# The last store of a fused MoE and FFN kernel, split by rows over two DMA queues

## What was changed

The last half group's store of 128 rows becomes two stores of 64 rows. SyncE issues the one of rows 0 to 63. ScalarE, after its last activation, waits for the same count of `out_done` and issues that of rows 64 to 127 on its own queue. SyncE's final wait counts one store more.

```diff
@@ block.sync
             sp.wait_ge(out_done, GROUPS)
             sp.dma_start(out[:, LAST[0]], x_raw[:, LAST[0]]).then_inc(stored, 16)
             sp.wait_ge(out_done, GROUPS + 1)
-            sp.dma_start(out[:, LAST[1]], x_raw[:, LAST[1]]).then_inc(stored, 16)
-            sp.wait_ge(stored, 16 * (GROUPS + 1))
+            sp.dma_start(out[0:64, LAST[1]], x_raw[0:64, LAST[1]]).then_inc(stored, 16)
+            sp.wait_ge(stored, 16 * (GROUPS + 2))
@@ block.scalar
+            def last_store():
+
+                act.wait_ge(out_done, GROUPS + 1)
+                act.dma_start(out[64:128, LAST[1]], x_raw[64:128, LAST[1]]).then_inc(stored, 16)
@@
             relus(3, 3)
+            last_store()
```

## What the kernel has to compute

```python
x = x + _L0_ffn_ref(_L0_cond_ref(x, cond_64, ...), ...)

# _L0_cond_ref
topk_w, topk_idx = jax.lax.top_k(scores, K)
gp = _leaky(jnp.einsum('th,ehm->etm', x, w_gate))
up = jnp.einsum('th,ehm->etm', x, w_up)
y_all = jnp.einsum('etm,emh->eth', gp * up, w_down)
y = (y_sel * topk_w[..., None]).sum(1).reshape(b, s, h)
p = _leaky(hidden_states @ sw_gate) * (hidden_states @ sw_up) @ sw_down
y = y + p

# _L0_ffn_ref
h = jax.nn.relu(jnp.einsum('nd,ebd->neb', xf, w1b) + b1b[None])
y = jnp.einsum('neb,ebd,ne->nd', h, w2b, mask)
y = y + b2[None, :]
```

## Baseline

| | |
|---|---|
| time, median of 3 | 83.68 us (83.67 to 83.98) |
| the profiled execution | 83.69 us, span 81.6 us |
| TensorE, busy share of the span | 95% |
| VectorE, ScalarE, GpSimd | 79%, 70%, 53% |
| share of the chain that ended last | TensorE 88%, DMA 5%, VectorE 1%, ScalarE 1% |

### Its profile

How to read it: one execution, slowest core, us unless ns; L and a number is a source line. 1 busy time by engine, 2 the same in 40 slices (tenths; PEclk the granted TensorE clock), 3 DMA queues, 4 the chain that set the end, 5 groups by cost and what they waited for, 6 DMA issues and landing times.

```text
span 81.6 us, 1278 instructions
## 1 busy us (share of the span) xinstructions
PE 77.4 (95%) x338; PEld 62.0 (76%) x338; DVE 64.1 (79%) x215; ACT 56.8 (70%) x129; POOL 43.1 (53%) x49
## 2 busy tenths in 40 slices
PE   4999999999999999999999999999999999999960
PEld 4747878878788687888887788888888888888950
DVE  0019498999999889999789968897998929995950
ACT  0656999999988777588799962899945693555600
POOL 7508879079998907699999693692230000000000
PEclk9999999999999999999999999999999999999999
DMA  0799960000000000000000000000003000300303
GB/s 15 169 346 383 404 242 4 0 0 4 0 8 0 4 0 0 0 0 0 0 0 0 0 0 0 8 0 4 0 0 129 0 0 0 129 0 0 137 0 129
DMA packets 2742, 4.31 MB, mean 53 GB/s; under 512 B 432, under 2 KB 1328, under 8 KB 2736
## 3 DMA queue, kind: packets, MB, share of 16 engines
q1 hardware_dynamic: 2160, 3.80, 13.1%
q10 hardware_dynamic: 576, 0.43, 1.7%
HBM read 3.19 MB, written 1.05 MB: 52 GB/s over the span
## 4 chain that ended last, share of the span: by engine, by line
PE 88%; DMA 5%; DVE 1%; ACT 1%; issue 0%
PE bank L931 15%; PE bank L933 15%; PE bank L932 15%; PE bank L1011 6%; PE bank L1017 6%; PE bank L1012 6%; DMA x_raw<-x_t 5%; PE bank L1054 4%; PE bank L1071 3%; PE bank L1065 3%; PE bank L1066 3%; PE bank L961 2%; PE bank L944 1%; PE bank L1082 1%; PE bank L1083 1%; DVE x_raw L647 1%
## 5 line engine op out<-in xcount | busy, mean ns | idle before, releaser
L238 POOL TENSOR_TENSOR h_lo<-h,h_hi 128x512 fp32r<-128x512 f32 x19 | 24.2, 1294 | 7.1 <-ACT h_hi L366 7.0
L357 ACT ACTIVATE act_g<-bank 128x512 f32<-128x512 f32 x20 | 11.9, 597 | 3.9 <-PE bank L933 3.0
L931 PE MATMUL bank<-x_hi,win_hi 128*128 128x512 f32 x36 | 14.4, 401 | 0.1
L933 PE MATMUL bank<-x_lo,win_hi 128*128 128x512 f32 x36 | 14.1, 390 | 0.0
L932 PE MATMUL bank<-x_hi,win_lo 128*128 128x512 f32 x36 | 14.0, 390 | 0.0
L366 ACT ACTIVATE h_hi<-h 128x512 fp32r<-128x512 f32 x20 | 12.1, 627 | 0.8 <-DVE h L628 0.7
L394 ACT ACTIVATE r_hi<-bank 128x512 fp32r<-128x512 f32 x16 | 9.2, 593 | 3.7 <-PE bank L1054 3.6
L620 DVE TENSOR_TENSOR gu<-bank,act_g 128x512 f32<-128x512 f32 x16 | 10.8, 677 | 0.9 <-issue 0.4
L628 DVE TENSOR_TENSOR h<-bank,gu 128x512 f32<-128x512 f32 x16 | 10.6, 683 | 0.7 <-PE bank L1002 0.6
L637 DVE SCALAR_TENSOR_TENSOR r_lo<-bank,r_hi 128x512 fp32r<-128x512 f32 x16 | 10.5, 678 | 0.1
L931 PEld LDWEIGHTS bank<-x_hi,win_hi 128*128 128x128 f32 x36 | 6.8, 188 | 2.6 <-issue 1.2
(11 more groups left out here) (122 smaller groups left out, 159.8 us busy)
## 6 DMA issues: line engine op xcount, KB each, us to landing
x_raw<-x_t SPq DMA_DIRECT2D x4, 256.0 KB, 6.4
out<-x_raw SPq DMA_DIRECT2D x3, 256.0 KB, 2.3
sel_sb<-select SPq DMA_DIRECT2D x1, 576.0 KB, 6.8
w_raw<-w_t SPq DMA_DIRECT2D x2, 256.0 KB, 7.5
win_raw<-w_in ACTq DMA_DIRECT2D x3, 128.0 KB, 4.7
wdn_raw<-w_down SPq DMA_DIRECT2D x1, 320.0 KB, 7.4
win_raw<-w_in SPq DMA_DIRECT2D x2, 128.0 KB, 4.4
out<-x_raw SPq DMA_DIRECT2D x2, 128.0 KB, 1.9
```

The costliest lines, as they stand in the source:

```text
L238: p.tensor_tensor(h_lo[g % 2][:, c, :], h[g % 2][:, c, :], h_hi[g % 2][:, c, :].bitcast(f32), ALU.subtract).then_inc(h_lo_ready, 1)
L357: a.activation(act_g[:, c, :], g_bank(g, c)[:, :], ACT.Prelu, alpha=LEAK).then_inc(gate_ready, 1)
L931: t_.matmul(dst, w_hi, m_hi, start=True, stop=False)
L933: return t_.matmul(dst, w_hi, m_lo, start=False, stop=stop)
```

## On the chip

Change in run time: +0.58%.

| | before | after |
|---|---|---|
| time, median | 83.68 us (83.46 to 83.98, 6 runs) | 84.14 us (84.06 to 84.32, 6 runs) |
| ratio, 95% interval | | 1.0058 (1.0040 to 1.0077) |
| the profiled execution, span | 83.69 us, 81.6 us | 84.06 us, 81.9 us |

The change made the kernel slower by 0.46 us by the medians, 0.49 us by the ratio. The page after has the same busy times on every engine to within 0.4%, so the difference lies in the tail. These are the lines of the timeline after (start, us, engine, line) that answer to the earlier trace rows.

A forecast was written before the change was run, and what follows sets the result against it. The prediction took the end to be one small transfer, the last store's 1.9 us to landing. Its terms summed to -0.2 to +0.1 us, likeliest near -0.03 us of 83.68 us: 83.65 us, range 83.40 to 83.95 us.

The forecast's parts named there:

- The waits ahead of the data and behind it stay: Last store's 1.9 us to landing: 0.7 to 0.8 us ahead of the data and 0.6 us behind it, both unchanged.
- A half of the bytes is worth up to 0.2 us if a queue's own pace matters: Last store's data: half the rows save up to half of the 0.4 us between 256 KB and 128 KB stores.
- The bytes get no more room from a second queue, and the two issues run side by side: Last store's data: both halves share 16 engines already full at 338 GB/s, issues run together; gain 0.
- ScalarE's issue is up to 0.1 us slower than SyncE's: Issue of ScalarE's half: median 0.45 us in its loads against 0.33 us on SyncE, up to 0.1 us later.
- Slower if ScalarE's queue, unused since 2 us, starts late: 84.18 us: Last landing: ScalarE's store starts late and interleaves badly, an extra 0.5 us; chance of over 0.5% slower 0.08.

## Review

### Why the prediction was wrong

The time was forecast as unchanged, 83.65 us in a range of 83.40 to 83.95 us, and came out at 84.14 us (83.68 us before, ratio 1.0058). **The main cause is the form of the halves: a store of 64 rows is slower from issue to landing than one of 128 rows with the same bytes, and that makes up 0.3 to 0.4 us of the loss of 0.49 us.** Long rows are not the reason, since the whole store has rows of 1 KB too. Four variants of the last store show it, each as a difference from the kernel before (ratio less one, times that kernel's median):

| last store | one half alone (64 KB, the other not stored) | both halves, side by side on two queues |
|---|---|---|
| halves of 128 rows x 512 B | -0.19 us | +0.13 us |
| halves of 64 rows x 1 KB | +0.18 us | +0.49 us (the change) |

Read down a column, the form of 64 rows costs 0.36 to 0.37 us, with a partner or without one. Read along a row, the second half costs 0.31 to 0.32 us, in either form. With the whole store as the start: half the bytes take 0.19 us off, the second half puts 0.32 us on, the form puts 0.36 us on: 0.49 us.

That the differences agree to 0.01 us is luck, as by the 95% intervals each entry is good to 0.08 to 0.16 us. The traces give a second measure: the time from VectorE's end to the span's end, one execution of each kernel, less the 2.32 us of the kernel before. Row by row it is -0.17 and +0.10 us, then +0.13 and +0.47 us. By it the form costs 0.30 us alone and 0.37 us with a partner, and the second half 0.27 and 0.34 us. The landings say the same: 1.73 and 2.03 us for a half alone, 2.00 and 2.36 us for the later of two.

Point by point:

- *The waits ahead of the data and behind it stay.* This step failed, in the wait ahead. From the issue to the first data it was 0.83 to 0.84 us for a store of 128 rows, whole or half as long; for 64 rows it was 1.18 us alone and 1.17 us in the change. 0.19 to 0.20 us of the difference shows as a longer issue, 0.53 us against 0.33 us; the other 0.14 us or so lie between the issue's end and the first data. The wait behind the data did not grow: alone, it was 0.40 us for 64 rows and 0.54 us for 128 rows of half the length. (The prediction's 0.7 to 0.8 us ahead of the data go by a stretch from 79.9 us that still held the data of the store before; the last store's own data starts at 80.10 us.) The prediction took the issue of 64 rows to cost no more than one of 128, from rows that held only stores of 128 rows.
- *A half of the bytes is worth up to 0.2 us if a queue's own pace matters.* The size was right for one half alone: 128 rows of 512 B with the other half left out landed in 1.7 us, not 1.9 us, and the kernel took 0.19 us less. It was not kept when the other half was stored too.
- *The bytes get no more room from a second queue, and the two issues run side by side.* No time was gained, as forecast, but the prediction priced the bytes at 338 GB/s with the engines full, and in the change engines as full (a share of 1.05) moved 236 GB/s: a packet of 1 KB was slower too, as shown below. The issues do run side by side, the data for the most part does not. Issued at the same moment on two queues, 128 rows each, they took 0.33 and 0.37 us, but ScalarE's half landed in 2.0 us and SyncE's in 1.8 us. In the change the first data of ScalarE's half came only after 80.6 us, some 1.45 us after its issue and behind SyncE's; its landing took 2.4 us, and 2.0 us when its issue was put 0.46 us behind SyncE's. Want of room does not explain that start: between 80.3 and 80.5 us the DMA engines were only 34% and 76% busy. So the split gives no overlap of the part ahead of the data that could pay for the second store: even in the good form it is slower than one store, ratio 1.0015 (1.0005 to 1.0024).
- *ScalarE's issue is up to 0.1 us slower than SyncE's.* That came from its loads. For the whole store of 128 rows ScalarE's issue took 0.35 us against 0.33 us on SyncE, and for 64 rows 0.53 to 0.55 us against 0.53 us.
- *Slower if ScalarE's queue, unused since 2 us, starts late: 84.18 us.* The time, which went with the outcome that was given a chance of 0.08, is near the measured one by luck. ScalarE's half did land late, but not because its queue had been unused: with the whole store on ScalarE the kernel took 83.67 us and the store landed in 1.9 us.

The Trainium skill's page "DMA: Bandwidth & Descriptors", in "Issuing engines are not separate DMA queues", says that DMAs started by different engines run on the same 16 DMA engines, and that starting them on several saves only the issuing time. By that rule a split gains next to nothing. The runs agree: the split by columns (two halves of 128 rows, side by side) gained nothing and cost 0.13 us.

Could the 64 rows run on fewer DMA engines? The lines of the run that stored only 64 rows (80.4 to 81.2 us; the queue line is packets, MB, share of 16 engines) speak against it:

```profile
DMA packets 80, 0.07 MB, mean 82 GB/s; under 512 B 16, under 2 KB 80, under 8 KB 80
...
q1 hardware_dynamic: 80, 0.07, 34.0%
```

There are 64 packets of data and 16 small ones. The Trainium skill's page "DMA: Bandwidth & Descriptors", in "Why a DMA increments its semaphore by 16 and not by 1", says that each DMA engine in use posts one increment. It also says that a transfer gets the largest number of engines up to 16 that divides the slowest dimension of both its sides; for 64 rows that makes 16. The 16 small packets agree.

The packets themselves were slower. The share of 34.0% over 0.8 us of 16 engines is 4.4 us for the 80 packets. This is the same line of the kernel before for its last store (80.1 to 80.8 us):

```profile
q1 hardware_dynamic: 147, 0.13, 56.2%
```

That is 6.3 us for 147 packets, all but three of them the last store's. A small packet takes 9 ns in the trace, so a packet of 1 KB took about 66 ns in the store of 64 rows and 47 ns in that of 128. The data of the 64 rows alone flowed for 0.45 us, and that of 128 rows of 512 B for 0.35 us. Put together, against 128 rows of 512 B alone, the first data came 0.34 us later, the data took 0.09 us longer and the wait behind it was 0.14 us shorter, which is about the 0.30 us by which the landing was later.

What stays open is why the 64 rows take longer to issue and to start, and why their packets are slower. The Trainium skill's page "Perfetto Trace Analysis", in "DMA Instruction — HWDGE (DVE, Sync)", counts a wait for the shared generator of descriptors into the issue's recorded time. That wait can't be the reason here, since the issue took 0.53 us with no other beside it. Other row counts, and 64 rows of another length, weren't tried.

### What to carry to other kernels

At the end of a kernel, price a smaller store by one of the same form: here 64 rows of 1 KB took 2.0 us from issue to landing, 128 rows of 512 B 1.7 us, and 128 rows of 1 KB 1.9 us. Splitting a last store of 128 KB over two queues did not pay in either form: ScalarE's half landed 0.2 to 0.3 us behind SyncE's, though issued at the same moment. When a store changes its number of rows, look at its recorded issue time and at the stretch until the first data, and take neither from a neighbour with another number of rows.

### What the runs showed of the hardware that was not expected

- A store of half the rows took longer to issue: 0.52 to 0.59 us for 64 rows of 1 KB (on both queues beside a partner or behind one, on SyncE's also alone), against 0.33 to 0.37 us for 128 rows of 512 B or 1 KB. Its packets of 1 KB took about 66 ns, against 47 ns.
- A queue that had carried nothing since the first microseconds was not late: ScalarE's store of 128 rows landed in 1.9 us, as on SyncE.
- Two stores issued at the same moment on two queues put their data one after the other for the most part: in 80.2 to 80.6 us of the change only SyncE's queue moved packets, in 80.8 to 81.4 us only ScalarE's, and only in the 0.2 us between did both.
